# A graph kernel's segment sum: one-hots as the stationary operand, messages streamed, and a second one-hot product per pair

### Which function is being tuned?

```python
total = jnp.concatenate([atom_src, atom_dst, nbr_fea], axis=1)
total = batch_norm(total @ W_full + b_full, bn1_g, bn1_b)
filter_fea, core_fea = jnp.split(total, 2, axis=1)
nbr_msg = jax.nn.sigmoid(filter_fea) * jax.nn.softplus(core_fea)
atom_update = jax.ops.segment_sum(nbr_msg, edge_dst, num_segments=atom_in_fea.shape[0])
...
h = jnp.maximum(_layernorm(x, axis=-1), 0.0)
x = x + _L1_gnn_ref(h, edge_index, edge_weight, 0, L1_gnn_W, L1_gnn_b)
```

### What does the change do?

The window products swap their operands: the one-hot of a half (128 edges x 32 nodes) is loaded as the stationary operand and the messages (128 x 65) are streamed, so that a sum comes out as nodes x features. The four halves of a pair go to the four quarters of the partitions of one PSUM block, `ps_w`, and the order of the products goes round the quarters. VectorE copies the block to SBUF (`wins`) and builds a second one-hot (`hot_n`, 128 x 128) that places the block's 128 rows in a window of 128 nodes from the pair's first node. One more product of the two gives features x nodes in `ps_n`, and one addition of 65 x 128 replaces four of 65 x 32. New setup computes each row's node, and a new condition checks that a pair's destinations lie in 128 nodes. The setup of that condition is left out below.

```diff
@@ -31,6 +31,7 @@
 WIN = 64
 WINB = 64
 WINH = 32
+WINP = 128
 EPS = 1e-5
 CAP = 40.0
 
@@ -145,7 +146,7 @@
         count = sb("count", [P, HI, -(-(N + WINH) // 4) * 4], u8)
         iota_w = sb("iota_w", [P, WIN])
         w_edge = sb("w_edge", [D, D])
-        agg = sb("agg", [F + 1, N + WIN])
+        agg = sb("agg", [F + 1, N + WINP])
         stats = sb("stats", [D, n_stats, 6])
 
         passed = sem("passed")
...
@@ -799,15 +801,22 @@
             over = sb("over", [P, 2, HALF], fp32, st)
             msg = sb("msg", [P, 4, SLOTS, F + 1], fp32, st)
             ps_m = [psum(f"ps_m{q}", [P, 4, P], st) for q in range(4)]
-            ps_s = [psum(f"ps_s{q}", [F + 1, 2, WINH], st) for q in range(4)]
+            ps_w = [psum(f"ps_w{b}", [P, F + 1], st) for b in range(2)]
+            ps_n = [psum(f"ps_n{b}", [F + 1, WINP], st) for b in range(2)]
+            wins = sb("wins", [P, 2, F + 1], fp32, st)
+            iota_n, node = sb("iota_n", [P, WINP], fp32, st), sb("node", [P, PAIRS + 1], fp32, st)
+            lane = sb("lane", [P, 1], fp32, st)
+            hot_n = sb("hot_n", [P, 2, WINP], fp32, st)
+            rises = sb("rises", [P, PAIRS + 1], fp32, st)
             rel_all = sb("rel_all", [P, NG, 2, 4], fp32, st)
             hot2 = sb("hot2", [P, 2, 2, SLOTS, WINH], fp32, st)
-            sums = WindowSums("b", st, agg, F + 1, ps_s[0][:, :, :].rearrange("p h w -> p (h w)"))
+            sums = WindowSums("b", st, agg, F + 1, ps_n[0][:, 0:WIN])
 
             sig_r, soft_r, msg_t_r = sem("sig_r"), sem("soft_r"), sem("msg_t_r")
             exp_c, capped, passed_over, logged = sem("exp_c"), sem("capped"), sem("passed_over"), sem("logged")
             msg_ps, msg_sb, ones_set = sem("msg_ps"), sem("msg_sb"), sem("ones_set")
             rels, hots_r, summed, added = sem("rels"), sem("hots_r"), sem("summed"), sem("added")
+            lanes, wins_sb, nodes_ps = sem("lanes"), sem("wins_sb"), sem("nodes_ps")
 
             def batches(eng, parts, unrolled):
 
@@ -878,23 +887,28 @@
                     def hots(k, r, n, last):
                         nu = 1 if last else 2
                         if late(k, 2):
-                            v.wait_ge(summed, 2 * k - 2)
+                            v.wait_ge(summed, k - 1)
                         nc.vector.tensor_tensor(hot2[:, r % 2, 0:nu, :, :].rearrange("p u s w -> p (u s) w"),
-                                                iota_w[:, 0:WINH].unsqueeze(1).to_broadcast([P, nu * SLOTS, WINH]),
+                                                iota_n[:, 0:WINH].unsqueeze(1).to_broadcast([P, nu * SLOTS, WINH]),
                                                 rel_all[:, ds(2 * k, nu), :, :].rearrange("p u h s -> p (u h s)").unsqueeze(2).to_broadcast([P, nu * SLOTS, WINH]),
                                                 ALU.is_equal).then_inc(hots_r, 1)
 
+                    def windows(k, r, n, last):
+                        rows = P // 2 if last else P
+                        b = r % 2
+                        if late(k, 2):
+                            v.wait_ge(nodes_ps, k - 1)
+                        nc.vector.tensor_scalar(hot_n[0:rows, b, :], iota_n[0:rows, :], node[0:rows, ds(k, 1)], None, ALU.is_equal)
+                        v.wait_ge(summed, k + 1)
+                        nc.vector.tensor_copy(wins[0:rows, b, :], ps_w[b][0:rows, :]).then_inc(wins_sb, 1)
+
                     def adds(k, r, n, last):
-                        for u in range(1 if last else 2):
-                            firsts = [v.value_load(base_i[0:1, ds(4 * k + 2 * u + h, 1)], min_val=0, max_val=N - 1) for h in range(2)]
-                            for h, first in enumerate(firsts):
-                                q = 4 * k + 2 * u + h
-                                if h == 0:
-                                    v.wait_ge(summed, 2 * k + u + 1)
-                                if late(q, 1):
-                                    v.wait_ge(added, q)
-                                window = agg[0:F + 1, ds(first, WINH)]
-                                nc.vector.tensor_tensor(window, window, ps_s[2 * (r % 2) + u][:, h, :], ALU.add).then_inc(added, 1)
+                        first = v.value_load(base_i[0:1, ds(4 * k, 1)], min_val=0, max_val=N - 1)
+                        v.wait_ge(nodes_ps, k + 1)
+                        if late(k, 1):
+                            v.wait_ge(added, k)
+                        window = agg[0:F + 1, ds(first, WINP)]
+                        nc.vector.tensor_tensor(window, window, ps_n[r % 2][:, :], ALU.add).then_inc(added, 1)
 
                     def all_windows(k, r, n, last):
                         for u in range(1 if last else 2):
@@ -904,8 +918,21 @@
                         if not general:
                             nc.vector.tensor_tensor(rel_all[:, :, :, :], dst_at[:, :, :].rearrange("p g (h s) -> p g h s", h=2),
                                                     base_bc[:, :, :].unsqueeze(3).to_broadcast([P, NG, 2, 4]), ALU.subtract).then_inc(rels, 1)
-                            v.wait_ge(rels, 1)
-                        parts = [(by_edge, 1), (all_windows, 1)] if general else [(hots, 1), (by_edge, 1), (adds, 2)]
+                            bases = base_bc[:, :, :].rearrange("p g h -> p (g h)")
+                            for q in range(4):
+                                at = slice(WINH * q, WINH * (q + 1))
+                                full = PAIRS if q >= 2 else PAIRS + 1
+                                done = nc.vector.tensor_tensor(rises[at, 0:full], bases[at, q:q + 4 * full - 3:4], bases[at, 0:4 * full - 3:4], ALU.subtract)
+                            done.then_inc(rels, 1)
+                            v.wait_ge(rels, 2)
+                            v.wait_ge(lanes, 2)
+                            for q in range(4):
+                                at = slice(WINH * q, WINH * (q + 1))
+                                full = PAIRS if q >= 2 else PAIRS + 1
+                                done = nc.vector.tensor_scalar(node[at, 0:full], rises[at, 0:full], lane[at, 0:1], float(-WINH * q), ALU.add, ALU.add)
+                            done.then_inc(rels, 1)
+                            v.wait_ge(rels, 3)
+                        parts = [(by_edge, 1), (all_windows, 1)] if general else [(hots, 1), (windows, 2), (by_edge, 1), (adds, 3)]
                         batches(v, ([(softplus_wide, 0)] if wide else []) + parts, not general and not wide)
                     when_fits(v, lambda wide: when_fits(v, partial(stage, wide)), bounded_i)
 
@@ -969,6 +996,10 @@
 
                 @block.gpsimd
                 def _(pool):
+                    nc.gpsimd.iota(iota_n[:, :], pattern=[[1, WINP]], base=0, channel_multiplier=0,
+                                   allow_small_or_imprecise_dtypes=True).then_inc(lanes, 1)
+                    nc.gpsimd.iota(lane[:, :], pattern=[[0, 1]], base=0, channel_multiplier=1,
+                                   allow_small_or_imprecise_dtypes=True).then_inc(lanes, 1)
                     nc.gpsimd.memset(msg[:, :, :, F:F + 1], 1.0).then_inc(ones_set, 1)
 
                     def multiply(k, r, n, last):
@@ -996,15 +1027,26 @@
 
                     def window_sums(k, r, n, last):
                         b = r % 2
+                        nu = 1 if last else 2
                         pe.wait_ge(hots_r, k + 1)
-                        for u in range(1 if last else 2):
-                            pe.wait_ge(msg_sb, 2 * k + u + 1)
-                            if late(k, 2):
-                                pe.wait_ge(added, 4 * k + 2 * u - 6)
-                            for s in range(SLOTS):
-                                done = nc.tensor.matmul(ps_s[2 * b + u][:, s // 4, :], msg[:, 2 * b + u, s, :], hot2[:, b, u, s, :],
-                                                        start=(s % 4 == 0), stop=(s % 4 == 3))
-                            done.then_inc(summed, 1)
+                        pe.wait_ge(msg_sb, 2 * k + nu)
+                        if late(k, 2):
+                            pe.wait_ge(wins_sb, k - 1)
+                        for s in range(4):
+                            for u in range(nu):
+                                for h in range(2):
+                                    q = 2 * u + h
+                                    done = nc.tensor.matmul(ps_w[b][WINH * q:WINH * (q + 1), :], hot2[:, b, u, 4 * h + s, :],
+                                                            msg[:, 2 * b + u, 4 * h + s, :], start=(s == 0), stop=(s == 3))
+                        done.then_inc(summed, 1)
+
+                    def node_sums(k, r, n, last):
+                        rows = P // 2 if last else P
+                        b = r % 2
+                        pe.wait_ge(wins_sb, k + 1)
+                        if late(k, 2):
+                            pe.wait_ge(added, k - 1)
```

(18 more changed lines are left out.)

### Where does the old version spend its time?

The page is one execution under the profiler, slowest core; times in us unless marked ns, Lnnn a source line. Parts: engine busy times, 40 slices in busy tenths (PEclk is TensorE's granted clock), DMA queues, the critical chain, the costliest instruction groups (busy, mean ns, idle before and its releaser), DMA issues. The chain is left out here.

```text
span 1634.1 us, 28235 instructions
## 1 busy us (share of the span) xinstructions
PE 1386.0 (85%) x5915; PEld 736.2 (45%) x5915; DVE 1071.0 (66%) x3311; ACT 669.7 (41%) x944; POOL 954.4 (58%) x877
## 2 busy tenths in 40 slices
PE   1389999999999999999999999996289989930799
PEld 1333333333333333333333333332089989920566
DVE  7166766776676777777667766774366566548883
ACT  0133433443343344443333434442486576113462
POOL 5377777777777777777777777773065635310000
PEclk9999999999998999999999999997575575555888
DMA  1355554555554555555545544552665574011000
GB/s 53 84 126 124 134 125 124 132 131 132 128 131 108 132 132 132 131 132 132 131 125 132 132 125 125 125 131 70 271 240 199 200 245 164 1 42 40 1 10 11
DMA packets 246300, 197.88 MB, mean 121 GB/s; under 512 B 185520, under 2 KB 193367, under 8 KB 239847
## 3 DMA queue, kind: packets, MB, share of 16 engines
q1 hardware_dynamic: 191303, 117.74, 25.6%
q10 hardware_dynamic: 29088, 52.97, 10.6%
q0 software_dynamic: 25856, 26.53, 7.8%
HBM read 140.14 MB, written 56.99 MB: 121 GB/s over the span
## 5 line engine op out<-in xcount | busy, mean ns | idle before, releaser
L436 POOL DMA_INDIRECT Z<-h_tab,idx x808 | 800.9, 991 | 274.5 <-issue 257.6
L582 PE MATMUL ps_tot<-hot_t,B_win 64*128 64x512 f32 x404 | 388.1, 1092 | 0.0
L470 DVE TENSOR_SCALAR hot_key<-iota_key,key 128x800 bf16<-128x800 int16 x808 | 357.5, 442 | 0.0
L619 PE MATMUL ps_cnt<-hot_key,hot_lo 128*128 128x416 bf16 (+1 forms) x1616 | 337.8, 370 | 0.0
L619 PEld LDWEIGHTS ps_cnt<-hot_key,hot_lo 128*128 128x128 bf16 x1616 | 164.9, 107 | 305.5 <-issue 222.2
L542 ACT ACTIVATE ZT<-ps_z 128x512 f32<-128x512 f32 x202 | 110.1, 594 | 374.7 <-PE ps_z L589 339.5
L594 PE MATMUL ps_tot<-ZT,w_edge 128*128 128x512 f32 x404 | 204.7, 630 | 39.3 <-ACT ZT L542 38.5
L469 DVE TENSOR_SCALAR hot_lo<-iota_lo,lo_f 128x128 bf16<-128x128 int16 x808 | 221.6, 274 | 2.2
L497 DVE BATCH_NORM_STATS2 stats<-tot 128x512 f32 (+1 forms) x200 | 138.6, 693 | 128.0 <-ACT tot L557 124.7
L557 ACT ACTIVATE tot<-ps_tot 128x512 f32<-128x512 f32 x202 | 120.7, 597 | 234.1 <-PE ps_tot L582 234.1
L549 ACT ACTIVATE count<-ps_cnt 128x416 f32 (+1 forms) x404 | 183.7, 509 | 79.1 <-DVE ps_cnt L482 58.2
(11 more groups left out here) (166 smaller groups left out, 994.3 us busy)
## 6 DMA issues: line engine op xcount, KB each, us to landing
total_d<-tot ACTq DMA_DIRECT2D x202, 256.0 KB
ring<-total_d SPq DMA_DIRECT2D x50, 1024.0 KB, 5.1
Z<-in_edge_attr SPq DMA_DIRECT2D x201, 128.0 KB
d_row<-in_dst SPq DMA_DIRECT2D x100, 256.0 KB
Z<-h_tab,idx POOLq DMA_INDIRECT x808
B_win<-b_tab SPq DMA_DIRECT2D x101, 32.0 KB
idx<-in_src SPq DMA_DIRECT2D x100, 4.0 KB
dst_at<-in_dst SPq DMA_DIRECT2D x100, 4.0 KB
```

What stands on the lines that cost most here:

```text
L436: pool.indirect_dma_start(Z[:, u, s, 0:F], None, h_tab[:, :], bass.IndirectOffsetOnAxis(ap=idx[:, u, s:s + 1], axis=0)).then_inc(gathered[ ...
L470: done = nc.vector.tensor_scalar(hot_key[:, h, s, :], iota_key[:, :], key[:, u, 1, 4 * h + s:4 * h + s + 1], None, ALU.is_equal)
L582: return nc.tensor.matmul(ps_tot[h][:, :], B_win[:, place, :], edges, start=False, stop=stop)
L619: last = nc.tensor.matmul(ps_cnt[h][k][:, :, :], hot_lo[:, h, s, :], hot_key[:, h, s, a0 * WINH:b0 * WINH], start=(s == 0), stop=(s == 3))
```

### How long did it take before?

| | us |
|---|---|
| median of 3 runs (lowest to highest) | 1638.12 (1634.27 to 1648.02) |
| the profiled execution, its own time | 1635.95 |
| its span in the trace | 1634.1 |
| busy in the span: TensorE / weight loads | 1386.0 / 736.2 |
| busy: VectorE / ScalarE / GpSimd | 1071.0 / 669.7 / 954.4 |
| L1005 window products, 1616 records, with their weight loads | 166.4, 168.3 |
| L994 transposes, 404 records | 88.9 |
| L882 one-hots / L897 window additions, x202 | up to 1.9 each / 36.8 in all |

### What was expected?

The prediction took TensorE at the lower clock to bound the second pass; 0.8 us less over 50 pairs, less 2 us of new setup, gives about 38 us and 1,600 us, range 1,570 to 1,675.

### Did it help?

Faster: a run takes 3.9% less time than it did.

| | before | after |
|---|---|---|
| median, us | 1636.73 (1634.27 to 1648.02) | 1574.54 (1572.96 to 1578.85) |
| span of the profiled execution | 1634.1 | 1571.0 |
| second pass, first to last transposes | 1185.5 to 1430.3: 244.8 | 1180.3 to 1368.1: 187.8 |
| mean time of a pair (pass / 50) | 4.90 | 3.76 |

The ratio is 0.9611, 95% interval 0.9562 to 0.9661: 62 us less. Of the 63.1 us between the two spans, 57.0 lie in the second pass. Another 5.2 lie ahead of it, almost wholly in code that the change leaves alone: the first transposes started between 1179.9 and 1190.7 us in the nine profiles of this study, with no order by kernel, so this part is scatter.

What follows compares the result with a forecast made beforehand.

Steps and rivals of the forecast that it cites:

- TensorE at the lower clock bounds the pass: Second pass: TensorE mostly at the lower clock, busy 153.8 of 160 us, a pair 5.23 us; other engines have room.
- a product with 32 loaded and 65 streamed columns is dearer, 79 ns at the higher clock (77 by its own rows), unless the quarters overlap: Window products: a streamed column costs two loaded, so 129 units become 162; 147 ns at lower clock, 79 at higher.
- overlapping quarters bring the products to about 2 us at the lower clock: Window products into different PSUM partitions may overlap; then a lower-clock pair takes about 1.66 + 2 + 0.6 = 4.2 us.
- slower, by quarters in turn at a low clock, 1,728 us: Second pass: no overlap and low clock, 7.0 us a pair, 90 us more; chance of slower by over 1%: 0.19.
- a pair of 4.2 us in place of 5.1, held by TensorE's sum or by the loop over the copies: Second pass: two good cases, overlap or higher clock, both end at 4.2 us a pair, 0.8 us less over 50 pairs.
- TensorE's sum: Pair with overlap at the lower clock: TensorE's transposes, products and second product, about 1.66 + 2 + 0.6 = 4.2 us.
- the loop over the copies: Pair without overlap at the higher clock: from products over copies to the next products, about 2.5 + 1.7 = 4.2 us.
- the round trip through the copies: Old pair at the higher clock: 4.0 us, set by waiting through VectorE's 1.28 us of copies rather than by TensorE.
- supply by ScalarE allows little less than 3.3 us a pair: Second pass: ScalarE's 101.9 us over some 31 pairs, 3.3 us a pair, leave little room below 4.2 us.
- VectorE loses three small additions and gains a copy and a compare of about equal cost: VectorE's work for a pair in the second pass: three small additions go, a copy and a compare come, about equal cost.
- 2 us for new setup: New setup of the change: 2 us, taken off the saving of 0.8 us over 50 pairs.

### Why the time came out below the forecast's middle

The forecast was 1,600 us with a range of 1,570 to 1,675; the kernel took 1,574.5 us, 62 us less than before where 38 were forecast. The direction and the first limit were right; the size was missed, because the forecast knew one limit of the pair and there were two, and because two of its prices were wrong. That the time still lies in the range, 4.5 us above its lower end, is in part luck: products that were cheaper than priced and overlooked register loads on VectorE made the gain larger, and a new compare that was taken to cost nothing took 22.6 us of it back.

**The main cause.** The second pass fell from 244.8 to 187.8 us because the change takes away two limits that lay one behind the other. The first is TensorE: at the lower clock its transposes and 32 window products fill the whole 5.2 us of a pair, and over the pass it was busy 95%. The second shows only when the first is gone: VectorE's own list for a pair, a one-hot, two copies, four additions and the four register loads that fetch the additions' window offsets. In a pair where the one-hot took 0.68 us (beside GpSimd's multiply it took up to 2.86 us in the old pass; the 1.9 us of the table before is too low) the list took 3.98 us, and 1.26 us of it VectorE stood idle between the second addition and the third while two offsets were loaded; only after the additions come the next one-hot and copies, which TensorE's next products need. The profile names the products as what ended that idle time; but in the old kernel with each one-hot streamed twice they had ended at least 2.2 us before the third addition in every pair, so these did not hold the additions up. Taking away the first limit alone gave 1.3% (each one-hot streamed twice, which raised the clock of the pass from 0.59 to 0.89) or 1.2% (half of the products left out), and both times the pass stopped at 225.5 to 226.3 us, with VectorE idle 74 us ahead of its additions. Taking away the second alone (one addition and one load a pair instead of four, with the other three windows left out of the sum) gave between nothing and 1%. Taking away both from the old kernel gave 5.4%, and a pass of 166.6 us. The change does both: its products take 0.67 or 1.10 us, and VectorE copies a pair's sums once and adds them with one addition and one load, so that its idle time ahead of the additions shrinks from 92.7 to 1.5 us.

**Forecast: TensorE at the lower clock bounds the pass.** Right at the lower clock: between 1,240 and 1,300 us of the old kernel TensorE was busy 60.0 of 60 us, and with three of four additions left out it was busy 258.5 of 258.9 us. But the forecast took the idle time of the other engines for room, and VectorE's was in large part register loads, which are not counted as busy.

**Forecast: a product with 32 loaded and 65 streamed columns is dearer, 79 ns at the higher clock (77 by its own rows), unless the quarters overlap.** Wrong. With four products in a row into one quarter of the PSUM partitions and then the next quarter, the 32 products took 1.40 us, 44 ns each, less than the former 64 ns. The step that failed is the price of a streamed column, taken from the total of 97 columns as if each streamed one cost two loaded ones. But streaming 64 columns instead of 32 in the old kernel left the 32 products at 2.08 against 2.05 us: the short stream had cost as much as one of twice the length, so the swap shortens the load and pays little for the longer stream. The Trainium skill, "TensorEngine Tiling (Array Packing)", section "Instruction Overhead", says that a matmul with a free dimension of 1 has the same latency as one of 60; by that rule the swap, which goes from 32 to 65 streamed columns, saves on the loads almost alone, and the trace agrees as far as 32 and 64 columns go (2.05 and 2.08 us).

**Forecast: overlapping quarters bring the products to about 2 us at the lower clock.** Overlap was right, its size was not: 1.10 us at the lower clock and 0.67 at the higher, half of the 2.37 and 1.40 us that the same products take quarter by quarter. Little of that reached the end: the pass is 10 us shorter with the overlap (187.8 against 197.8 us), as VectorE's 180 us of work were the same in both.

**Forecast: slower, by quarters in turn at a low clock, 1,728 us.** The quarters one after another were run: 1,591 us with a granted clock of 0.91 over the pass. Longer streams went with the higher clock, as in the old kernel with doubled streams.

**Forecast: a pair of 4.2 us in place of 5.1, held by TensorE's sum or by the loop over the copies.** Wrong at both ends. From the first to the last transposes the old pair took 4.90 us; 5.1 us divides a longer stretch of 257 us. The measured pair is 3.76 us and it is VectorE's: 180.3 of 187.8 us busy. The 4.0 us of the old pairs at the higher clock, which the forecast put down to the round trip through the copies, were VectorE's list with its additions and register loads: from the one-hot at 1,214.85 us to the next it is 3.98 us, with 1.26 us of idle time between additions. This list is what the change shortens. In the new order one-hots are built while the products run, and the addition waits for a product that is long done.

**Forecast: supply by ScalarE allows little less than 3.3 us a pair.** No run contradicts it: the old kernel without both limits, the new one without the second one-hot and the new one with a short multiply stopped at 3.33, 3.30 and 3.20 us a pair, with ScalarE busy 147.5 to 149.0 of 159.9 to 166.6 us. ScalarE itself was not changed in any run.

**Forecast: VectorE loses three small additions and gains a copy and a compare of about equal cost.** Wrong on both sides. With the three additions went three register loads, which the forecast left out. And the new compare is where part of the possible gain went. It took 1.18 us on the mean: 0.27 us while GpSimd is idle, 2.4 us beside GpSimd's multiply, ending with it. With the multiply cut to an eighth the same compare took 0.29 us. Leaving the compare out after the first two pairs took the pass from 187.8 to 165.2 us, so it costs 22.6 us as placed. The Trainium skill, "SBUF — State Buffer", section "Who interferes with whom", says that VectorE in a two-port mode, which tensor_scalar can enter, and GpSimd exclude each other for a whole instruction; the trace agrees: the compare that began 0.50 us into a multiply ended 0.07 us after it.

**Forecast: 2 us for new setup.** The setup's eight short instructions take 2.0 us on VectorE, but they lie beside ScalarE's first batch: from ScalarE's table load to the first transposes it is 16.9 us before and after. It cost nothing there.

What stays open: how the 57 us divide between the shorter products and VectorE's new order inside the changed kernel. The runs show each limit taken away from the old kernel, not from the new one, and no run keeps the additions and drops their register loads alone.

### What carries over to other kernels?

When an engine is busy nearly all of a stage, look at what the stage does in the few places where that engine is quicker: here pairs at the higher clock still took 4.0 us, with the next limit in plain sight as 1.26 us of idle time between VectorE's additions. Check the cause that a profile names for idle time: here the named products had ended at least 2.2 us earlier, and the time went into two register loads that do not count as busy. Count a gain for one limit only up to the next one, and expect two small gains to make a large one when their limits lie in a row. And price a new VectorE instruction on SBUF operands by what it takes beside GpSimd's work, not by its time alone: 2.4 us against 0.27 here.

### What did the runs show of the hardware?

- An fp32 product with 64 streamed columns took the time of one with 32 (2.08 against 2.05 us for 32 of them, with 65 loaded columns), and with the longer streams the granted clock over the pass was 0.89 instead of 0.59. Work that was thrown away made the kernel 1.3% faster.
- TensorE was busy 95% of the old pass and was granted the lower clock for most of it; with all but the streams as before, it ran at the higher one for most of it.
- Work for fp32 products into different quarters of the PSUM partitions ran at the same time, even with all 128 rows in use and only 65 columns streamed: 0.67 us for 32 in turn over the quarters, 1.40 us quarter by quarter.
- A register load of one window offset took VectorE's instruction stream 0.30 us. Two of them with their checks left VectorE idle 1.26 us between additions of 0.18 us, and the profile gave TensorE as the cause.
